# Perceiver block with a decaying-state scan: transposed context issued one batch sooner, two reciprocals of the decay as products

**Profiler page.** How to read it: one execution, slowest core, us unless ns; L and a number is a source line. 1 busy time by engine, 2 the same in 40 slices (tenths; PEclk the granted TensorE clock), 3 DMA queues, 4 the chain that set the end, 5 groups by cost and what they waited for, 6 DMA issues and landing times.

```text
span 1066.6 us, 23095 instructions
## 1 busy us (share of the span) xinstructions
PE 989.1 (93%) x8840; PEld 832.3 (78%) x8840; DVE 613.2 (57%) x1285; ACT 581.3 (54%) x1439; POOL 367.8 (34%) x484
## 2 busy tenths in 40 slices
PE   4889899998999999999989999899898999999997
PEld 3667788787878788787877878788687878877775
DVE  3655647475574747566573755647366574736452
ACT  2545536656564656556455565646556465655431
POOL 1323424334342524334242342424234242423220
PEclk9889889999999999999998999999899999999998
DMA  7313121222213222222221222122122321223000
GB/s 265 104 60 102 60 73 55 80 81 74 91 55 100 69 66 64 73 91 66 88 72 46 80 74 85 60 89 59 52 90 61 95 71 54 64 66 95 3 10 20
DMA packets 58011, 79.00 MB, mean 74 GB/s; under 512 B 10288, under 2 KB 39856, under 8 KB 57904
## 3 DMA queue, kind: packets, MB, share of 16 engines
q1 hardware_dynamic: 56192, 76.38, 22.9%
q10 hardware_dynamic: 1712, 1.16, 0.4%
HBM read 73.05 MB, written 4.46 MB: 73 GB/s over the span
## 4 chain that ended last, share of the span: by engine, by line
PE 61%; SPq 13%; DVE 8%; ACT 6%; issue 6%; DMA 5%; POOL 2%; DVEq 0%; POOLq 0%; ACTq 0%
SPq L293 13%; PE gb L350 9%; PE scores L409 6%; PE gb L473 6%; PE gb L534 5%; PE acc L440 5%; PE scores L413 5%; PE ptp L423 4%; PE acc L436 4%; DMA raw_t<-in_ctx_t 4%; PE acc L441 3%; ACT probs L648 3%; PE gb L573 3%; PE gb L583 3%; DVE xn L798 3%
## 5 line engine op out<-in xcount | busy, mean ns | idle before, releaser
L1032 POOL TENSOR_TENSOR t_l<-raw_t,t_h 128x516 fp32r<-128x516 f32 x128 | 164.6, 1286 | 263.8 <-PE scores L413 161.5
L648 ACT ACTIVATE probs<-scores,small 128x257 f32<-128x257 f32 x256 | 119.1, 471 | 143.2 <-DVE small L804 143.0
L804 DVE TENSOR_REDUCE small<-scores 128x2 f32<-128x514 f32 x128 | 88.2, 689 | 122.5 <-PE scores L413 122.4
L1041 POOL TENSOR_TENSOR ptm<-probs,head 128x32 f32<-128x32 f32 x128 | 35.1, 274 | 286.6 <-DVE probs L811 286.6
L423 PE MATMUL ptp<-ident,probs 128*128 128x128 f32 x512 | 82.3, 285 | 52.6 <-DVE probs L811 51.0
L423 PEld LDWEIGHTS ptp<-ident,probs 128*128 128x128 f32 x512 | 61.1, 147 | 61.9 <-DVE probs L811 60.4
L655 ACT ACTIVATE t_h<-raw_t 128x516 fp32r<-128x516 f32 x96 | 61.3, 639 | 67.0 <-DMA raw_t<-in_ctx_t 67.0
L811 DVE TENSOR_TENSOR probs<-probs,small 128x514 f32<-128x514 f32 x128 | 90.9, 710 | 4.4
L440 PE MATMUL acc<-pt,raw_n 128*128 128x256 f32 x256 | 91.9, 441 | 0.0
L659 ACT ACTIVATE pt<-ptp 128x512 f32<-128x512 f32 x128 | 77.1, 603 | 24.3 <-PE ptp L423 22.7
L409 PE MATMUL scores<-t_h,qk_h 128*128 128x258 f32 x256 | 85.6, 335 | 2.2 <-DVE qk_l L858 2.2
(11 more groups left out here) (167 smaller groups left out, 2791.7 us busy)
## 6 DMA issues: line engine op xcount, KB each, us to landing
raw_t<-in_ctx_t SPq DMA_DIRECT2D x128, 258.0 KB, 3.1
raw_n<-in_ctx_n SPq DMA_DIRECT2D x128, 192.0 KB, 2.4
xb<-in_x SPq DMA_DIRECT2D x16, 256.0 KB, 2.7
vsp<-tail_values SPq DMA_DIRECT2D x256, 2.0 KB
out<-ob SPq DMA_DIRECT2D x16, 256.0 KB, 2.2
xin<-in_x SPq DMA_DIRECT2D x15, 256.0 KB, 2.9
khat<-in_wq ACTq DMA_DIRECT2D x1, 512.0 KB, 5.1
wv<-in_wv SPq DMA_DIRECT2D x1, 512.0 KB, 6.4
```

Source lines behind the costliest of these rows:

```text
L648: go(probs[n % 2][:, r, 0:L], scores[:, r, 0:L], ACT.Exp, bias=nmax[:, r:r + 1], accum_out=rsum[:, r:r + 1]).then_inc(s["exp_ready"], 1)
L804: v_.tensor_reduce(nmax[:], scores[:, :, 0:L], AX.X, ALU.max, negate=True)\
L1032: p_.tensor_tensor(t_l[m % 2][:], raw_t[m % RING][:], t_h[m % 2][:].bitcast(F32), ALU.subtract)\
```

**Starting point.**

| | before |
| --- | --- |
| median of 3 runs | 1065.13 us (1057.7 to 1067.92) |
| profiled execution, its own time | 1068.83 us |
| span of the profile | 1066.6 us |
| TensorE (PE) busy | 989.1 us, 93% |
| VectorE (DVE) busy | 613.2 us, 57% |
| ScalarE (ACT) busy | 581.3 us, 54% |
| mean granted TensorE clock | 0.966 |
| ScalarE waiting for `raw_t` (L655) | 67.0 us, 15 times, longest 5.7 us |
| SP's issue of one small load of `vsp` (L293) | 543 ns median, 256 in all |
| `raw_t`, issue to landing | 3.1 us median |
| reciprocal into `inv` (L920), 128x128 | 898 ns median |
| scalar_tensor_tensor into `su` (L911), 128x128 | 0.41 us |

**Computes.**

```python
# x: (128, 32, 256), context: (128, 257, 192), 8 heads of 64, all float32
# 1. cross attention
q, k, v = x @ Wq, context @ Wk, context @ Wv        # split into heads
attn = softmax(q k^T * 64 ** -0.5)                  # 32 queries x 257 keys
x = x + (attn v) @ Wo + bo
# 2. recurrence over the 32 rows, 4 heads of 64
w = sigmoid(xn @ Wx @ Ww + bw); k = xn @ Wk; v = xn @ Wv; r = sigmoid(xn @ Wr)
state = (1.0 - w)[..., None] * state + k[..., None] * v[..., None, :]
out = einsum('bhd,bhde->bhe', r, state)
x = x + out @ Wo
# 3. low-rank feed-forward
x = x + gelu((x @ U1) @ V1 + b1) @ U2 @ V2 + b2
```

**Patch.** In the main loop SP now issues `raw_t` for batch n + 4 rather than n + 3, and does so ahead of all else in the step, with `raw_n` for batch n + 3 right behind it. The small loads of `vsp`, the store, and the loads of `xb` and `x` come after both. One `load_t` more stands before the loop. The waits of each load are the same: for `raw_t` that the low part of the buffer's last batch is made, for `raw_n` that the product of its last batch is done.

On VectorE only the first of three reciprocals (`i0`) stays one. `i1` and `i2` become `max(a_j, A_MIN) * inv_(j-1)`, each behind the one before it. `i2` and `pr` move from ahead of the row maxima (`nmaxs`) of the seventh batch of a round to behind them. As `vt` shares memory with `a`, its copy on ScalarE now waits for the fifth of the decay's signals rather than the second.

```diff
             for n in range(1, RING):
                 load_t(n)
                 load_n(n)
+            load_t(RING)
             load_x(2)
             for i in range(0, LAST + 2):
                 for b in range(G):
                     n = i * G + b
+
+                    if n + RING + 1 < B:
+                        load_t(n + RING + 1)
+                    if n + RING < B:
+                        load_n(n + RING)
+                    if b == 5 and i < NG:
+                        load_tail_values(i)
                     if b == 2 and 0 <= i - 3 < NG:
                         store(i - 3)
                     if b == 2 and i < NG:
                         load_xb(i)
-                    if b == 5 and i < NG:
-                        load_tail_values(i)
                     if b == 0 and 3 <= i + 2 < NG:
                         load_x(i + 2)
-                    if n + RING < B:
-                        load_t(n + RING)
-                        load_n(n + RING)
             sp.wait_ge(out_done, 16 * NG)
...
                     elif n == "v":
-                        act.wait_ge(s["dec_ready"], DECAYS * g + 2)
+                        act.wait_ge(s["dec_ready"], DECAYS * g + 5)
                         drain(n, g, go(vt[:], t[:], ACT.Copy))
...
+                elif n == "i0":
+                    marks[n] = sign(v_.reciprocal(inv4[:, :, 0:1], su4[:, :, 0:1]))
                 elif n[0] == "i":
+
                     j = int(n[1])
-                    marks[n] = sign(v_.reciprocal(inv4[:, :, j:j + 1], su4[:, :, j:j + 1]))
+                    need(marks[f"i{j - 1}"])
+                    marks[n] = sign(v_.scalar_tensor_tensor(inv4[:, :, j:j + 1], a4[:, :, j:j + 1], A_MIN,
+                                                            inv4[:, :, j - 1:j], ALU.max, ALU.mult))
...
-                    [["i2-1", "pr-1"], [], ["rh-1", "ln0+2"]],
+                    [[], ["i2-1", "pr-1"], ["rh-1", "ln0+2"]],
```

**Estimate beforehand.** The prediction took TensorE to bound the kernel, except once per group of eight batches. 40.3 us of idle time and 17 us of clock, together 57 us, come off, giving 1008 us, range 992 to 1030.

**Effect.** Change in run time: -5.2%.

The changed kernel takes 1006.8 us (median of 4 runs, 1006.1 to 1007.27) against 1061.41 us before: a ratio of 0.948 with a 95% interval of 0.942 to 0.954. The prediction was 1008 us.

A forecast was written before the change was run, and what follows sets the result against it.

The forecast's parts named there:

- TensorE's 40.3 us of idle time ahead of the transposes: Steady part, 16 waits before TensorE's transposes while the transposed context is late: all 40.3 us, 2.5 us a group, go.
- 17 us for the clock: Granted TensorE clock, lowered behind idle stretches: 17 us should return once that idle time goes.
- five windows of about a group each: Windows of 66 or 67 us with the clock at 0.97, 0.92, 0.97, 0.97 and 0.92, summed to 17 us.
- the shorter products: VectorE: two 898 ns reciprocals become operations of about 410 ns, saving 1 us a group, off the path.
- moving the last reciprocal and `pr` behind the row maxima: VectorE: the move starts the exponentials sooner; no size was given.
- 57 us: Whole predicted gain: 40.3 us of TensorE's idle time together with 17 us of clock.
- 4 us of slack for the load behind the small ones: SP's queue: the context load delayed by the 9.4 us burst still has some 4 us to spare, an estimate.
- 6 us for their use: SP's queue: the sixteen tail values, issued one batch later, have 6 us to spare before their product, an estimate.
- The rival: Later burst delays next load or WV product as before, normalisation adds 1 us in 16 groups: 1080 us; slower, chance 0.03.

**Why the prediction was right, and what it put down to the wrong part.**

**The cause.** The gain came from asking for the transposed context one batch sooner. Before, sixteen small loads took SP 9.4 us per group, and the context load behind them landed 4.5 us after ScalarE was ready for it (67.0 us in 15 waits). With nothing changed but `raw_t` issued four batches ahead instead of three, still behind those small loads, the kernel took 1012.45 us, against 1059.8 us without. With the loads only reordered and no batch of lead gained, it took 1078.42 us. The reordering in itself is no part of the gain.

**The idle time.** The prediction said that TensorE's 40.3 us of idle time ahead of the transposes, and not ScalarE's 67.0 us, is what comes back. In the changed kernel 1.4 us of it are left. Taking TensorE's idle time rather than the wait of the engine that stood before the load was the right step. But it gave all 40.3 us to the loads: with the loads changed alone 9.5 us were left, in 16 short waits.

**The clock.** The prediction added 17 us for the clock, which fell after such idle stretches. It summed five windows of about a group each and left out a sixth: from 90 to 156 us the clock was 0.90, which by the same sum is 6.6 us more, an estimate. In the profiled executions TensorE's busy time fell by 24.1 us for the same matmuls and the mean clock rose from 0.966 to 0.992. That profile of before had a lower clock than most runs of its kernel. Between a run of 1056.52 us at a clock of 0.977 and one of 1069.31 us at 0.963, a unit of clock is worth some 910 us; drawn on to 0.992 this gives 1043 us, so about 19 of the 54.6 us between the medians are clock and 36 are idle time. With TensorE's idle stretch filled by six matmuls per group and the context as late as ever, the clock was 0.992 and the time 1048.68 us; less 4.5 us by which the filling was too long, 1044 us, which makes the clock's part 17 us. Both are estimates, and they put it at 17 to 19 us. The term was about right, in part by luck: the window left out and the low clock of the profile that it was read from made up for each other.

This bears on the Trainium skill, page "TensorE: Matmul & The Clock Gate", section "Part 1: The HAM clock gate (the "warmup" mystery)", which says that the default state of that clock is the throttled one and that activity releases it. The traces agree: with TensorE idle from 556 to 559 us the clock went to 0.50, and with such stretches filled it stayed at 1.00.

**VectorE.** This is the step that missed, though it did not move the forecast. The prediction put the shorter products off the path, which holds: with reciprocals in their stead the kernel took 1007.17 us against 1006.8 us. (They took 617 ns each in the mean, not about 410.) It also said that moving the last reciprocal and `pr` behind the row maxima starts the exponentials sooner, but gave that no value. With the loads changed and VectorE left alone the kernel took 1012.8 us, and TensorE waited 9.5 us ahead of the transposes; with the move added 1007.17 us and 1.9 us. So the move is worth about 6 us, and only once the context is on time: VectorE's part without the loads' took 1064.07 us against 1061.28 us, ratio 1.001 (0.997 to 1.006). A wait that the late context covered had become the next one. The sum holds the move all the same, since the whole 40.3 us stand in it and both parts are in the change. That it came within 1.2 us is luck: it took 57 us off a median of 1065.13 us, where the kernel before has 1061.41 us with a fourth run and the gain was 54.6 us.

**Slack.** The prediction estimated 4 us of slack for the load behind the small ones and 6 us for their use. In the group at 411 us `raw_t` is issued at 411.10 us and ScalarE takes it up at 417.08 us; the three loads of that stretch landed 2.9 to 3.6 us after their issue, so the slack is 2.4 to 3.1 us. The product that reads the small loads starts at 421.50 us, 10 us after the last of them was issued; when they land the profile does not show. The rival, that the burst would hold up the next load or that product as much as before, at 1080 us, failed on this. The reordered kernel without the lead, at 1078.42 us, shows that it was a real one.

**What to carry to other kernels.**

Where a queue works in program order, as SP's does here, a long burst of small DMAs in it is paid by the first load behind it that is wanted sooner than the burst lasts. Ask for that load one step earlier, if its buffer is free by then; moving the burst about only picks another victim. Price such a stall by the idle time of the engine that bounds the kernel, add what its clock loses after the stall, and then ask which of the waits that the stall covered will end last once it is gone.

**What the runs showed that was not expected.**

VectorE's busy time did not fall (613.2 to 614.3 us), although 32 reciprocals of 898 ns became products. With VectorE's part alone, and the loads as before, it did fall, to 603.3 us. In the changed kernel the normalisation of the probabilities grew from 710 to 794 ns in the mean of 128, 10.8 us in all. Before and after (busy us, mean ns, idle us before it):

```profile
L811 DVE TENSOR_TENSOR probs<-probs,small 128x514 f32<-128x514 f32 x128 | 90.9, 710 | 4.4
L814 DVE TENSOR_TENSOR probs<-probs,small 128x514 f32<-128x514 f32 x128 | 101.7, 794 | 4.4
```

VectorE and GpSimd (POOL) in the changed kernel, at one such place:

```profile
405.54 0.98 DVE L934 TENSOR_TENSOR pr<-inv,tot 128x256 f32<-128x256 f32 x1
406.44 0.15 DVE L812 RECIPROCAL small<-small 128x2 f32<-128x2 f32 x1
406.63 1.60 DVE L814 TENSOR_TENSOR probs<-probs,small 128x514 f32<-128x514 f32 x1
...
404.14 2.10 POOL L1088 TENSOR_TENSOR khat<-ke,cf 128x128 f32<-128x128 f32 x3
406.20 1.48 POOL L1040 TENSOR_TENSOR t_l<-raw_t,t_h 128x516 fp32r<-128x516 f32 x1
```

The normalisation, 0.69 us elsewhere, takes 1.60 us here. GpSimd's subtraction starts before it and ends at 407.68 us; 0.69 us behind that is 408.37 us, and it ends at 408.23 us. The Trainium skill, page "SBUF — State Buffer", section "SBUF: two separate sides", says that a VectorE operation with two SBUF inputs and a GpSimd operation that reads SBUF take turns for a whole instruction, and the trace agrees in this place, to 0.14 us. The context on time does not bring the two together by itself: with the loads changed alone the mean is 696 ns, with VectorE's part alone 710 ns, with the loads and the move but the reciprocals kept 731 ns, and only with the shorter products too 794 ns. So most of what the shorter products save on VectorE goes into a longer normalisation. It costs nothing yet, as TensorE turns these probabilities at 408.36 us, 0.1 us after they are done, but there is no slack left at this place.

Moving the two context loads ahead of the burst, with no more lead, took 1.6% more time than the kernel before, where I had expected a small gain. The same lateness, met one batch later, ran into the GELUs and held a PSUM bank, which kept TensorE's waits in the steady part as long as they were (41.5 us against 40.3). What made it slower still was traced only in part: 5.4 us more idle time of TensorE in the first 90 us.
